# Moving wq, the reads of the spilled activations and one weight load, and reordering the first convolution's matmuls

**Trace summary.** One profiled execution on the slowest core, in us unless ns is written; L12 is line 12 of the kernel. 1 busy time (PEld: TensorE's weight loads), 2 busy tenths in 40 slices (PEclk: granted clock), 3 DMA queues, 4 the chain that ended last, 5 costly groups with the idle time before them and its releaser, 6 DMA issues.

```text
span 138.6 us, 1666 instructions
## 1 busy us (share of the span) xinstructions
PE 129.3 (93%) x624; PEld 106.8 (77%) x624; DVE 89.8 (65%) x144; ACT 52.2 (38%) x88; POOL 0.6 (0%) x6
## 2 busy tenths in 40 slices
PE   7999989999999199999994999999999999999992
PEld 7777869888987077887883788778888788898891
DVE  3749999974885989999303999999910207701231
ACT  4399048559735693550069750060000104200000
POOL 1000000000000000000000000000000000000000
PEclk9999999999999959999999599999999999999999
DMA  3999999966399007032998000000241000000233
GB/s 134 344 365 374 411 414 377 415 253 140 99 263 252 7 0 151 0 76 58 348 235 189 2 0 0 0 0 0 77 166 64 0 0 0 0 0 5 76 118 109
DMA packets 14423, 19.14 MB, mean 138 GB/s; under 512 B 9136, under 2 KB 9808, under 8 KB 13520
## 3 DMA queue, kind: packets, MB, share of 16 engines
q1 hardware_dynamic: 14416, 19.04, 43.0%
HBM read 14.84 MB, written 4.19 MB: 137 GB/s over the span
## 4 chain that ended last, share of the span: by engine, by line
PE 48%; DVE 22%; DMA 13%; ACT 8%; issue 5%; SPq 1%; DVEq 0%; ACTq 0%
PE bank L708 11%; PE bank L709 11%; PE bank L710 11%; DMA w_raw<-in_lora_up 4%; DMA spilled<-x 3%; DMA x_sb<-spilled 3%; PE bank L704 3%; PE bank L766 3%; DVE mask_sb L522 3%; PE bank L767 3%; PE bank L772 3%; DVE x L489 2%; DMA w_raw<-in_attn_w2t 2%; DVE s L461 2%; DVE s_lo L479 2%
## 5 line engine op out<-in xcount | busy, mean ns | idle before, releaser
L708 PE MATMUL bank<-z_hi_sb,ffn_hi 128*128 128x512 f32 (+1 forms) x36 | 14.1, 391 | 0.0
L709 PE MATMUL bank<-z_hi_sb,ffn_lo 128*128 128x512 f32 (+1 forms) x36 | 13.8, 384 | 0.0
L710 PE MATMUL bank<-z_lo_sb,ffn_hi 128*128 128x512 f32 (+1 forms) x36 | 13.7, 381 | 0.0
L565 DVE TENSOR_TENSOR x<-bank,x 128x512 f32<-128x512 f32 x7 | 4.7, 689 | 13.6 <-PE bank L710 13.6
L709 PE MATMUL bank<-s_hi,cond_lo_sb 128*128 128x512 f32 (+1 forms) x36 | 13.2, 366 | 0.0
L710 PE MATMUL bank<-s_lo,cond_hi_sb 128*128 128x512 f32 (+1 forms) x36 | 13.2, 366 | 0.0
L708 PE MATMUL bank<-s_hi,cond_hi_sb 128*128 128x512 f32 (+1 forms) x36 | 13.2, 366 | 0.0
L766 PE MATMUL bank<-z_hi_sb,down_hi 128*128 128x512 f32 x32 | 12.7, 397 | 0.0
L767 PE MATMUL bank<-z_hi_sb,down_lo 128*128 128x512 f32 x32 | 12.5, 390 | 0.0
L364 ACT CAST z_hi_sb<-mask_sb 128x512 fp32r<-128x512 f32 x8 | 5.0, 620 | 13.2 <-DVE mask_sb L522 13.2
L724 PEld LDWEIGHTS bank<-mix,x_sb 128*128 128x128 f32 x64 | 8.4, 191 | 0.4
(11 more groups left out here) (129 smaller groups left out, 258.5 us busy)
## 6 DMA issues: line engine op xcount, KB each, us to landing
x_sb<-in_x SPq DMA_DIRECT2D x8, 256.0 KB, 7.1
x<-in_x_t SPq DMA_DIRECT2D x2, 1024.0 KB, 9.3
spilled<-x SPq DMA_DIRECT2D x8, 256.0 KB, 2.8
x_sb<-spilled SPq DMA_DIRECT2D x8, 256.0 KB, 6.2
out<-x SPq DMA_DIRECT2D x7, 256.0 KB, 2.0
w_raw<-in_attn_w SPq DMA_DIRECT2D x4, 256.0 KB, 3.7
w_raw<-in_attn_w2t SPq DMA_DIRECT2D x4, 256.0 KB, 4.0
mask_sb<-in_mask SPq DMA_DIRECT2D x2, 512.0 KB, 6.3
```

The lines of the kernel that those rows point to most:

```text
L565: nc.vector.tensor_tensor(x1[:, g, c, :], out_ps[c][:, :], x1[:, g, c, :], ALU.add).then_inc(out_ok, 1)
L708: pe.matmul(dst, lhs_hi, rhs_hi, start=first, stop=False)
L709: pe.matmul(dst, lhs_lo, rhs_hi, start=False, stop=False)
L710: return pe.matmul(dst, lhs_hi, rhs_lo, start=False, stop=last)
```

**Old kernel.**

| quantity | value |
|---|---|
| time, median of 3 runs | 141.39 us (140.72 to 141.44) |
| profiled execution, its own time | 140.42 us |
| its span in the trace | 138.6 us |
| mean granted TensorE clock | 0.975 |
| TensorE busy | 129.3 us (93%), 624 matmuls |
| VectorE busy | 89.8 us (65%) |
| ScalarE busy | 52.2 us (38%) |
| chain that ended last | PE 48%, DVE 22%, DMA 13%, ACT 8% |
| DMA moved | 19.14 MB, mean 138 GB/s |

**Computes.**

```python
# cond, b = per-sample 1x1 convolution (a mix of 8 kernels by softmax of an MLP of cond_128), B, C, L = 32, 32, 512
attn = einsum('ds,td->st', w1, w2) * sparse_mask
x = x + gelu(einsum('bds,st->bdt', agg_w @ x + agg_b, attn) + b2)
z = conv1d(x, weight, groups=4, taps=9, pad=4) + (cond_128 @ c_weight.T)[:, :, None] + bias[None, :, None]
base = einsum('bsi,oi->bso', z, W_org)
q = z.mean(axis=1) @ Wq.T
coeffs = softmax(q @ lora_keys.T / sqrt(128))
h = einsum('bsi,eir->bser', z, lora_down)
x = x + base + einsum('be,bser,ero->bso', coeffs, h, lora_up)
```

**Modification.** wq gets a place of its own in `s32` and is loaded behind the W_org weights. The edge rows are zeroed right after the mask is applied. Reads of spilled chunks stand right behind their spills for group 0, and the load of the up weights stands ahead of the last two spills of group 1. `cond` issues its four bias matmuls first, `y_pair` takes the first two attention chunks of group 1 together, and `conv` goes over the four groups in three passes. ScalarE's and VectorE's work is reordered to match, the Exp table is loaded ahead of the up weights' halves, and one h chunk moves ahead of the router's scores.

```diff
--- before.py
+++ after.py
@@ -129,7 +129,7 @@
         gelu_sb = s32
         main32, h32 = x_sb[:, 0:TG, :], x_sb[:, TG:NT, :]
         z32, edge32 = mask_sb, mask_sb
-        wq_sb = mask_sb[:, 0, :]
+        wq_sb = s32[:, 3, :]
         mix_prod = s32[:, 0:2, :].rearrange("p a (u o k) -> p (a u) o k", o=C, k=KC)
         mix_rows = s32[:, 2, 0:TG * C].rearrange("p (u o) -> p u o", u=TG)
         agg_terms = s32[0:B, 3, 0:C * KC].rearrange("b (o k) -> b o k", k=KC)
@@ -264,11 +264,11 @@
             sp.dma_start(down_raw[:, :, :], lora_down).then_inc(down_in, 16)
             load_x1(0)
             load_x(1)
-            sp.wait_ge(s_masked, Q)
-            sp.dma_start(wq_sb, wq).then_inc(wq_in, 16)
             sp.wait_ge(w2_hi_ok, Q - 1)
             sp.wait_ge(w2_lo_ok, Q)
             sp.dma_start(ffn_raw[:, :, :], ffn_w).then_inc(ffn_in, 16)
+            sp.wait_ge(s_lo_ok, Q)
+            sp.dma_start(wq_sb, wq).then_inc(wq_in, 16)
             load_x1(1)
 
             spill(0, 0)
@@ -277,15 +277,18 @@
             sp.wait_ge(edge_zero, 2)
             regroup(0, 0)
             spill(0, 2)
+            regroup(0, 1)
             spill(0, 3)
-            for n in range(1, Q):
-                regroup(0, n)
-
-            for n in range(Q):
-                spill(1, n)
+            regroup(0, 2)
+            regroup(0, 3)
+
+            spill(1, 0)
+            spill(1, 1)
             sp.wait_ge(down_hi_ok, Q)
             sp.wait_ge(down_ok, Q)
             sp.dma_start(up_raw[:, :, :], lora_up).then_inc(up_in, 16)
+            spill(1, 2)
+            spill(1, 3)
             sp.wait_ge(main_hi_ok, Q)
             sp.wait_ge(main_lo_ok, Q)
             sp.wait_ge(edge_zero, 4)
@@ -405,34 +408,35 @@
                     nc.scalar.copy(edge_w2[rows, g], src[rows, g, :].bitcast(F32).rearrange("p (g o) -> p g o", g=GROUPS).unsqueeze(2)
                                    .broadcast_to([ER, GROUPS, RP, PG])).then_inc(ctx_w_ok, 1)
 
+            act.wait_ge(const_in, 16)
+            nc.scalar.copy(flat(edge2)[2 * ER:P, :].rearrange("p (n b) -> p n b", b=BG),
+                           cpart("onehot", P, 2 * ER).unsqueeze(1).broadcast_to([P - 2 * ER, M * GROUPS, BG])).then_inc(onehot_ok, 1)
             act.wait_ge(ctx_step, 3)
             context_weights(slice(2 * ER, 3 * ER), ctx_hi)
             gelu(0, 0)
             context_weights(slice(3 * ER, P), ctx_lo)
             gelu(0, 1)
-            act.wait_ge(const_in, 16)
-            nc.scalar.copy(flat(edge2)[2 * ER:P, :].rearrange("p (n b) -> p n b", b=BG),
-                           cpart("onehot", P, 2 * ER).unsqueeze(1).broadcast_to([P - 2 * ER, M * GROUPS, BG])).then_inc(onehot_ok, 1)
+            act.wait_ge(down_in, 16)
+            hi_of_weight(down_raw, down_hi, down_hi_ok, (0, 1))
             gelu(0, 2)
             act.wait_ge(keys_mm, 1)
             nc.scalar.copy(folded_keys[:, :, :], keys_ps.rearrange("p (q e) -> p q e", q=Q)).then_inc(keys_ok, 1)
             gelu(0, 3)
-            act.wait_ge(down_in, 16)
-            hi_of_weight(down_raw, down_hi, down_hi_ok, (0, 1))
-            act.wait_ge(ffn_in, 16)
             for q in range(Q):
                 hi_of_cond(1, q)
             hi_of_edge(0)
             hi_of_main(0)
-            hi_of_weight(down_raw, down_hi, down_hi_ok, (2, 3))
             gelu(1, 0)
             gelu(1, 1)
+            hi_of_weight(down_raw, down_hi, down_hi_ok, (2, 3))
+            act.wait_ge(ffn_in, 16)
             hi_of_weight(ffn_raw, ffn_hi, ffn_hi_ok, (0, 1))
             for grp in range(GROUPS):
                 hi_of_z(0, grp)
             gelu(1, 2)
             hi_of_weight(ffn_raw, ffn_hi, ffn_hi_ok, (2, 3))
             gelu(1, 3)
+            load_table(ACT.Exp, 2)
             act.wait_ge(up_in, 16)
             act.wait_ge(y_mm, 2 * Q)
             hi_of_weight(up_raw, up_hi, up_hi_ok, range(Q))
@@ -614,6 +618,8 @@
             dve.wait_ge(mix_ok, 1)
             for q in range(Q):
                 mask_chunk(q)
+            dve.wait_ge(s_masked, Q)
+            zero_edges()
             for q in range(Q):
                 lo_of_s(q)
             for q in range(Q):
@@ -624,37 +630,37 @@
             nc.vector.tensor_tensor(ctx_lo[:, :, :], ctx32[:, :, :], ctx_hi[:, :, :].bitcast(F32), ALU.subtract).then_inc(ctx_step, 1)
             dve.wait_ge(s_lo_ok, Q)
             mix_group(1)
+            bias_group(1)
             residual(0, 0)
-            bias_group(1)
-            residual(0, 1)
             dve.wait_ge(conv_hi_ok, 2)
             nc.vector.tensor_tensor(conv_lo[:, :], conv_raw[:, 0, :], conv_hi[:, 0, :].bitcast(F32), ALU.subtract).then_inc(conv_lo_ok, 1)
-            residual(0, 2)
-            dve.wait_ge(keys_mm, 1)
-            zero_edges()
-            residual(0, 3)
+            residual(0, 1)
             for g in range(NG):
                 nc.vector.tensor_tensor(edge_w2[0:2 * ER, g].rearrange("p g s o -> p (g s o)"), conv_raw[0:2 * ER, 1, :],
                                         conv_hi[0:2 * ER, 1, :].bitcast(F32), ALU.subtract).then_inc(conv_lo_ok, 1)
-            for q in range(Q):
-                lo_of_cond(1, q)
+            residual(0, 2)
             lo_of_weight(down_raw, down_hi, down_lo, down_hi_ok, down_ok, (0, 1))
+            residual(0, 3)
+            lo_of_cond(1, 0)
+            lo_of_cond(1, 1)
             second_edge(0)
+            lo_of_cond(1, 2)
+            lo_of_cond(1, 3)
             lo_of_edge(0)
             lo_of_main(0)
             residual(1, 0)
             residual(1, 1)
-            lo_of_weight(down_raw, down_hi, down_lo, down_hi_ok, down_ok, (2, 3))
             transpose_z(0, 0)
             transpose_z(0, 1)
             lo_of_z(0, 0)
             transpose_z(0, 2)
             lo_of_z(0, 1)
             transpose_z(0, 3)
+            lo_of_weight(down_raw, down_hi, down_lo, down_hi_ok, down_ok, (2, 3))
             lo_of_z(0, 2)
             lo_of_z(0, 3)
+            sum_z(0)
             residual(1, 2)
-            sum_z(0)
             residual(1, 3)
             dve.wait_ge(z_hi, GROUPS)
             dve.wait_ge(z_lo, GROUPS)
@@ -662,14 +668,14 @@
             zero_edges()
             lo_of_weight(ffn_raw, ffn_hi, ffn_lo, ffn_hi_ok, ffn_ok, range(Q))
             router(0)
+            dve.wait_ge(y_mm, 2 * Q)
+            lo_of_weight(up_raw, up_hi, up_lo, up_hi_ok, up_ok, range(Q))
             coef_to_rows(0)
             for j in range(Q):
                 scale_h(0, j)
             second_edge(1)
             lo_of_edge(1)
             lo_of_main(1)
-            dve.wait_ge(y_mm, 2 * Q)
-            lo_of_weight(up_raw, up_hi, up_lo, up_hi_ok, up_ok, range(Q))
             for j in range(Q):
                 lo_of_h(0, j)
             for grp in range(GROUPS):
@@ -710,14 +716,15 @@
                 return pe.matmul(dst, lhs_hi, rhs_lo, start=False, stop=last)
 
             def cond(g):
+
                 pe.wait_ge(bias_ok, g + 1)
+                for q in range(Q):
+                    if g:
+                        pe.wait_ge(cond_lo, q + 1)
+                    pe.matmul(cond_ps[q][:, :], ones_r[:, :], bias_rhs[:, g, :], start=True, stop=False)
                 pe.wait_ge(mix_ok, g + 1)
                 pe.wait_ge(x_in[g], 16 * TG)
                 for q in range(Q):
-                    if g:
-                        pe.wait_ge(cond_lo, q + 1)
-
-                    pe.matmul(cond_ps[q][:, :], ones_r[:, :], bias_rhs[:, g, :], start=True, stop=False)
                     for u in range(TG):
                         t = g * TG + u
                         dst = cond_ps[q][:, :].rearrange("p (o b) -> p o b", b=BG)[:, :, u * BT:(u + 1) * BT]
@@ -726,6 +733,22 @@
 
             def y_terms(c, q, lhs, rhs, first=False, last=False):
                 return pe.matmul(y_ps[c][:, :], lhs[:, q, c * P:(c + 1) * P], rhs[:, q, :], start=first, stop=last)
+
+            def y_pair():
+                for n in range(2):
+                    pe.wait_ge(gelu_ok, n + 1)
+                for q in range(Q):
+                    pe.wait_ge(cond_hi, Q + q + 1)
+                    for c in CHUNKS[0:2]:
+                        y_terms(c, q, s_hi, cond_hi_sb, first=q == 0)
+                for c in CHUNKS[0:2]:
+                    for q in range(Q):
+                        y_terms(c, q, s_lo, cond_hi_sb)
+                for c in CHUNKS[0:2]:
+                    for q in range(Q):
+                        pe.wait_ge(cond_lo, Q + q + 1)
+                        mm = y_terms(c, q, s_hi, cond_lo_sb, last=q == Q - 1)
+                    mm.then_inc(y_mm, 1)
 
             def y_chunk(n):
                 c = CHUNKS[n]
@@ -738,20 +761,25 @@
                 mm.then_inc(y_mm, 1)
 
             def conv(g):
+                def dst(grp):
+                    return z_ps[g][grp][:, :].rearrange("p (m b) -> p m b", b=BG)
+
+                def cols(grp):
+                    return slice(grp * P, (grp + 1) * P)
+
```

(39 more changed lines are left out.)

**Effect.** Faster: a run takes 4.1% less time than it did.

The changed kernel takes 135.22 us (median of 4 runs, 134.47 to 135.91) against 141.41 us before (4 runs, 140.72 to 141.56): 6.2 us less, ratio 0.959 with a 95% interval of 0.951 to 0.967. Its profiled execution took 135.41 us over a span of 133.6 us, 5.0 us less span than before.

The account below looks back on a forecast made before the run. The prediction took TensorE as nearly always busy where the change acts, losing time only at two waits and the slow clock behind them: 141.4 - 8.2 + 0.8 = 134.0 us, range 132.3 to 137.2.

Parts of the forecast that it names:

- The step on that wait: Router coefficients: up weights, issued at about 56 us, land near 62, so 1.7 us wait and 1.7 us slow clock go.
- The step on the first wait: Before the first convolution: last read at about 44 us, not 46.5; 3.0 us wait goes, or all but some tenths.
- That part of the forecast: First convolution: three passes start on high halves alone and want low halves only after 16 matmuls, which hides the first wait.
- The costs charged against it: At the h matmuls, up to 1 us waiting for z's high halves, and wq landing later; 0.8 us in the sum.
- The strongest way to no gain: Convolution groups end together, transposes delay h matmuls some 4 us, clock falls, late wq stalls key matmuls; ends at 141.6 us.
- 8.2 us: TensorE's total loss to both waits and the slow clock behind them: 3.0 + 1.7 + 1.75 + 1.7 us.
- The first wait's 1.75 us: Slow clock behind the first wait: 5.0 us at 0.85 and 10.0 us at 0.90 lose 0.75 + 1.0 us.

**Why the prediction was right, and which step of it missed.**

**The main cause.** The up weights arrive in time for the router. ScalarE takes their high halves before the router's exponentials, and a few base matmuls on, TensorE's next matmul wants the router's coefficients. Before, the load was issued at 64.4 us, behind a spill whose residual addition stood behind a 3.6 us sum on VectorE, and landed at 70.4; TensorE then waited 1.7 us and ran 4.3 us at a granted clock of 0.60. VectorE's timeline before, the sum and the addition:

```profile
59.68 3.65 DVE L534 TENSOR_REDUCE zsum<-mask_sb 128x64 f32<-128x2048 f32 x1
63.25 0.68 DVE L489 TENSOR_TENSOR x<-x,s 128x512 f32<-128x512 f32 x1
```

After, the load is issued at 59.1 us and is there by 63.9, and neither loss happens: the stage from the first base matmul to the second convolution takes 11.2 us in place of 14.7, which is 3.6 of the 5.0 us that the span lost. With the load alone moved in the old kernel that stage took 11.2 us as well; its four runs took 136.0 to 137.6 us (median 136.8), against 138.9 to 145.7 us (median 141.4) of the seven runs of the old kernel beside them. With the load alone put back in the new kernel the time rose from 135.2 to 143.2 us. Left behind the last spill, but with VectorE's last residual additions ahead of the sum, it went out at 61.1 us and the kernel took 134.9 us. So it is the time of issue that pays.

**The step on that wait held.** 1.7 us of waiting and 1.7 us of slow clock were forecast to go, 3.4 us in sum; the trace shows 3.6. The load was put at 56 us and went out at 59.1, which cost nothing: it may land as late as 67.4 us, as the run with the early residual additions shows, where TensorE did not wait for the coefficients.

**The step on the first wait failed.** Each chunk of activations is written to DRAM (spilled) and read back in another layout. The step said that reads placed right behind their spills bring the last read in at about 44 us in place of 46.5, so that the 3.0 us wait of TensorE before the first convolution and the 1.75 us of slow clock behind it go, or all but some tenths. The first reads did start sooner, at 34.0 in place of 36.0 us, but the last one was there only at 46.2 us; 1.8 us of the wait stayed, and the clock fell to 0.85 and 0.90 as before. Of 4.75 us came 1.3. What an early read gained, the last spill lost: it took 5.8 us in place of 4.6, and the last read 3.0 in place of 4.5. The DMA engines were full for most of that spill (busy shares of 1.23 and 1.07 from 38 to 42 us). With the reads put back behind all spills the last read was there at the same 46.2 us and the time was 135.5 us. From the issue of the last spill to ScalarE's first high half, four traces with early reads took 8.8 to 9.9 us and three with late reads 8.5 to 9.2. With 28 of the 32 rows of each of group 0's two edge reads left out, less stood ahead of the last spill: it took 4.1 us, the wait fell to 0.9 us and the kernel took 132.75 us. On the order of the ring the Trainium skill, "DMA: Bandwidth & Descriptors", section "Queues, rings and completion order", says that each DMA engine takes the descriptors of one ring in ring order; the longer last spill behind early reads agrees, 5.8 us against 4.6 before and 3.8 with the reads put back.

**The last spill did not go out sooner either**, at 37.38 us in place of 37.32, though its gelu was ready at 35.0 in place of 36.0 us. VectorE took 1.3 us of low halves of the down weights ahead of the last residual addition, which began at 36.4 us, and SyncE's queue held, ahead of the last spill, the early reads of the second chunk, which waited until 36.4 us for that chunk's own spill to land. What an earlier issue would have brought was not measured.

**What the first wait did give** came in the main from the start of the convolution: 0.76 us from ScalarE's first high half to the first matmul in place of 1.80. That part of the forecast, three passes that start on the high halves alone, held in kind, but it hid about 0.7 us of the wait and not nearly all of it. The convolution in one pass took 136.6 us, but its runs spread from 134.3 to 138.7, so its size rests on the trace alone: 0.7 us there. The other 0.3 us between the kernels before and after is VectorE, which before was still at the edge rows when the first high half was done (until 47.4 against 47.1 us).

**The costs charged against it did not come.** 0.8 us was set down for h matmuls (the product with the down weights) that wait for late transposes and for a late wq. The trace has no wait at either; from the first convolution to the first base matmul both kernels take 23.3 us. It was close: the last high halves of z were done at 58.6 us, and the first h matmul started at 58.9. The strongest way to no gain, 4 us lost at the transposes, had no part in it.

**Why the total still fits.** 8.2 us less 0.8 of cost makes 7.4 us to come off; 6.2 did. That the missed 3.4 us of the first wait shows so little is luck: 0.8 us was not lost, and the median before lies 1.0 us above its profiled execution, from which the waits were read, where the one after lies 0.2 us below.

**The slow clock is not a fixed price.** The first wait's 1.75 us was read from one trace as if each run paid it. Of the changed kernel's four runs two had a mean clock of 0.987 (135.41 and 135.91 us) and two 0.998 and 1.00 (134.47 and 135.03 us). With only the load moved in the old kernel two of four runs kept the clock at 1.00, the profiled one behind a wait of 2.9 us, while in the profiled run of the changed kernel it fell behind 1.8 us. Three traces in which the clock stayed up (only the load moved, early residual additions, shortened edge reads) took 21.8 to 21.9 us from the first convolution to the first base matmul, in place of 23.3: the price is 1.4 to 1.5 us where it is paid. Averages over the two pairs of runs, few as they are, give 0.9 us and 1.3 us. The Trainium skill, "TensorE: Matmul & The Clock Gate", section "What's actually happening", calls the point at which the clock changes run-variable, since the chip's look at the engine does not start with the kernel; these runs agree that it varies, and none of them shows the reason.

**What to carry to other kernels.**

- Follow a late load back to its issue, and then to what the queue was waiting for there: here a spill waited for an addition that stood behind a 3.6 us sum nobody needed yet. Either moving the load (136.8 us by itself) or moving the addition cures it.
- Where the DMA engines were already full, the order of transfers only moved the time from one to the other. Look at their busy share in the stretch first; if it is near 1, take bytes out of it or ask for less of the data before the work starts, as the first pass of the convolution does.
- Before a transfer is reordered, see what its own issue waits for: here a residual addition behind other work, and reads ahead of it in the queue that wait for an earlier landing.
- When a wait goes, see whether it has moved: with the reads put back the convolution no longer waited, and the attention matmuls waited 2.0 us in its place.

**What was not expected.**

- The granted clock fell behind a wait of 1.8 us in one profiled run and stayed at 1.00 behind one of 2.9 us in another kernel's, and behind one of 1.9 us in a kernel that is the changed one but for the order of a load and a sum. The changed kernel's own runs lie about 1 us apart by it.
- The new order of work without the early load is no better than the old kernel, 143.2 us (141.0 to 145.7) against 141.4 us (138.9 to 145.7): it puts both last residual additions behind the sum, and in its profiled run, the slowest, the load goes out at 68.1 us.
- The table load of ScalarE, 1.28 us and on the chain before, cost nothing in its old place once the up weights were there early: it ran inside a wait.
